# Order of the value products in an attention kernel: one burst of two parts behind the third product of the maxima

**Profile.** How to read it: one execution, slowest core, us unless ns; L and a number is a source line. 1 busy time by engine, 2 the same in 40 slices (tenths; PEclk the granted TensorE clock), 3 DMA queues, 4 the chain that set the end, 5 groups by cost and what they waited for, 6 DMA issues and landing times.

```text
span 144.5 us, 1963 instructions; the slowest of 8 cores (138.3 to 144.5 us)
## 1 busy us (share of the span) xinstructions
PE 113.1 (78%) x623; PEld 43.2 (30%) x623; DVE 100.5 (70%) x183; ACT 95.4 (66%) x131; POOL 67.6 (47%) x136
## 2 busy tenths in 40 slices
PE   6509999027998678987999999999939909688890
PEld 2104573001232122222332244455222203244450
DVE  5506543219799867885789957993599799789912
ACT  3000439801758979965999898985888599869630
POOL 8960261602223256663846271100899983797000
PEclk9975799965599999999999999999995985699999
DMA  3999999659499997895000000077000000000011
GB/s 81 141 182 211 275 202 187 165 179 306 170 307 156 146 123 122 267 354 203 6 1 1 1 5 1 6 278 308 0 2 0 0 0 0 0 5 0 0 73 73
DMA packets 8509, 16.39 MB, mean 113 GB/s; under 512 B 1284, under 2 KB 4756, under 8 KB 7732
## 3 DMA queue, kind: packets, MB, share of 16 engines
q1 hardware_dynamic: 7972, 15.49, 41.4%
q0 software_dynamic: 240, 0.66, 2.2%
q10 hardware_dynamic: 288, 0.13, 1.5%
HBM read 12.46 MB, written 0.52 MB: 90 GB/s over the span
## 4 chain that ended last, share of the span: by engine, by line
PE 39%; DMA 22%; DVE 13%; SPq 11%; ACT 5%; POOL 4%; issue 3%; DVEq 0%; ACTq 0%; POOLq 0%
DMA mb<-mask 9%; PE sm L321 8%; DMA q_rows<-max_row 7%; PE pv L350 7%; DMA k_rows<-probs 6%; PE st L334 6%; SPq L219 5%; PE st L516 4%; DVE negmax L630 4%; SPq L224 3%; PE misc L350 2%; PE misc L543 2%; DVE probs L787 2%; PE st L412 2%; PE sm L381 2%
## 5 line engine op out<-in xcount | busy, mean ns | idle before, releaser
L630 DVE TENSOR_REDUCE negmax<-sm 128x1 f32<-128x512 f32 x64 | 42.1, 685 | 14.1 <-PE sm L321 12.9
L893 ACT ACTIVATE probs<-st 128x1024 f32<-128x1024 f32 x32 | 32.5, 1024 | 8.1 <-PE st L334 7.4
L321 PE MATMUL sm<-k_rows,q_rows 128*128 128x512 bf16 x64 | 26.6, 424 | 8.9 <-DMA k_rows<-probs 6.4
L1063 POOL TENSOR_SCALAR raw<-raw,wstat 128x512 f32<-128x512 f32 x32 | 24.3, 774 | 8.1 <-DVE wstat L649 8.1
L334 PE MATMUL st<-q_rows,k_rows 128*128 128x512 bf16 x64 | 19.1, 381 | 3.7 <-DMA q_rows<-max_row 3.7
L412 PE MATMUL sm<-zeros 128*128 128x512 bf16 x37 | 14.0, 535 | 4.9 <-ACT probs L958 3.7
L873 ACT ACTIVATE spare<-raw 128x1024 bf16<-128x1024 f32 x11 | 11.5, 1049 | 9.5 <-DMA raw<-w 9.4
L1046 POOL CAST max_parts<-negmax 128x4 bf16<-128x4 f32 x16 | 3.0, 186 | 29.6 <-DVE negmax L630 29.6
L350 PE MATMUL pv<-probs,vone 128*32 128x256 f32 x192 | 14.7, 389 | 0.0
L321 PEld LDWEIGHTS sm<-k_rows,q_rows 128*128 128x128 bf16 x64 | 6.3, 100 | 27.0 <-DVE negmax L630 14.6
L306 PE MATMUL st<-xs,probs 128*128 128x512 f32 x16 | 10.0, 782 | 5.0 <-DMA probs<-wk 5.0
(11 more groups left out here) (158 smaller groups left out, 193.2 us busy)
## 6 DMA issues: line engine op xcount, KB each, us to landing
raw<-w SPq DMA_DIRECT2D x8, 1024.0 KB, 8.1
k_rows<-probs SPq DMA_DIRECT2D x11, 128.0 KB, 5.0
q_rows<-probs SPq DMA_DIRECT2D x8, 128.0 KB, 4.9
q_rows<-ln_g SPq DMA_DIRECT2D x1, 1024.0 KB, 5.4
k_rows<-ln_b SPq DMA_DIRECT2D x1, 1024.0 KB, 7.2
xs<-x SPq DMA_DIRECT2D x1, 512.0 KB, 6.3
q_rows<-probs POOLq DMA_DIRECT2D x4, 128.0 KB, 7.8
out<-raw SPq DMA_DIRECT2D x2, 256.0 KB, 2.0
```

What stands on the lines that cost most here:

```text
L321: pe.matmul(sm[:, i % 2], q_rows[:, o, hl, P * i:P * (i + 1)], k_rows[:, o, hl], start=True, stop=True).then_inc(sm_ready, 1)
L630: dve.tensor_reduce(negmax[:, head % 2, i:i + 1], sm[:, i % 2], AX, ALU.max, negate=True).then_inc(sm_read, 1)
L893: act.activation(probs[:, head % (2 * GH), 2 * half:2 * half + 2], st[:, 2 * half:2 * half + 2], ACT.Exp).then_inc(exp_done, 1)
L1063: pool.tensor_scalar(piece(i, n, p), piece(i, n, p), wstat[:, i, 2:3], ROUND, ALU.mult, ALU.add).then_inc(w_scaled[i], 1)
```

**Timings so far.**

| | before |
|---|---|
| median of 3 runs | 147.51 us (145.97 to 153.44) |
| profiled execution, span of the slowest core | 144.5 us (cores 138.3 to 144.5) |
| TensorE matmul busy | 113.1 us, 78% |
| VectorE busy | 100.5 us, 70% |
| ScalarE busy | 95.4 us, 66% |
| GpSimd busy | 67.6 us, 47% |
| row maxima, 64 reductions | 42.1 us, mean 685 ns |
| values products `pv`, 192 instructions | 14.7 us, mean 389 ns |
| chain of waits, largest shares | PE 39%, DMA 22%, DVE 13% |

**Computes.**

```python
Q, K, V = (proj(Wq), proj(Wk), proj(Wv))
att = jnp.einsum('bhqd,bhkd->bhqk', Q, K) * (1.0 / math.sqrt(Dh)) + b[0]
att = att * m + (1.0 - m) * NEG_INF
att = jax.nn.softmax(att, axis=-1)
y = jnp.einsum('bhqk,bhkd->bhqd', att, V)      # -> (B, C, T)
h = silu(bitlinear158(y, w1, b1))              # 512 -> 2048, quantised rows and weights
h = layer_norm(gelu(h), ln_g, ln_b)
return x + bitlinear158(h, w2, b2)             # 2048 -> 512
```

**Modification.** In the slots that don't open a group (4, 5, 6, 7, 9, 10 and 11) the first part of a key tile's values is no longer issued between products 0 and 1 of the maxima. It is issued right ahead of the second part, behind product 2 and `row_out` and ahead of product 3. Instructions, operands and their number stay as they are.

```diff
                     max_scores(slot + LAG, 0)
                     late = slot in VALUES_SLOT[TT::TT]
-                    if not late:
-                        group_values(0)
                     max_scores(slot + LAG, 1)
                     keys(slot, 0, 1)
 ...
                     max_scores(slot + LAG, 2)
                     if slot > -LAG:
                         row_out(slot + LAG - 1)
                     if not late:
+                        group_values(0)
                         group_values(1)
                     max_scores(slot + LAG, 3)
                     keys(slot, 2, 3)
```

**Estimate beforehand.** VectorE starving once a slot makes a loop through product 3's reduction the bound. Slots 9 to 11 (+0.25 us), 7 (+0.43) and 4 to 6 (up to 0.1 each) give about +0.7: 147.51 + 0.7 = 148.2 us, range 146.8 to 149.3.

**Effect.** The kernel now needs 1.1% more time.

Nine runs of the changed kernel have a median of 148.28 us (146.86 to 155.03), nine of the kernel before 147.08 us (145.97 to 155.63). The ratio, changed over before, is 1.0107 with a 95% interval of [1.0057, 1.0158]: about 1.6 us slower. The medians are those of all runs, so their quotient is not the ratio. A second comparison of the same two kernels gave 1.0053 [0.9996, 1.0111], about 0.8 us, which alone would not exclude a difference of nothing.

The account below looks back on a forecast made before the run.

Parts of the forecast that it names:

- A second part costs 0.43 us: On TensorE, a second part of the values right behind the first costs 1.07 - 0.64 = 0.43 us.
- TensorE alone would need 2.85 us a slot: Slots 9 to 11: by TensorE's issue order alone, a slot would take 2.85 us after the change, against about 3.08.
- The loop of 3.1 to 3.15 us: Per slot: 1.31 us to product 3, 0.43 until its reduction, 0.67 for it, hand-over, product 1, 0.66 to product 2.
- Slots 9 to 11 at +0.25 us: Slots 9 to 11 lose 0.03 to 0.08 us each; with shifts at entry and exit, +0.25 us.
- Slot 7 at +0.43 us: Slot 7: the first part, free ahead of a 1.40 us row DMA wait, now runs behind it: +0.43 us.
- Slots 4 to 6 at up to 0.1 us each, perhaps absorbed: Slots 4 to 6 lose up to 0.1 us each, which the wait for the row DMA may absorb.
- The rival, a saving of 0.23 us a slot up to 1.6 us: VectorE's queue covers the burst; seven slots save up to 0.23 us each, giving 145.9 us; no separate chance given.

**Why the prediction was right, and what in it was not.**

**The main cause.** The change made the kernel about 1% slower: by 1.07% [0.57, 1.58] in the first comparison (medians 148.28 against 147.08 us), by 0.53% [-0.04, 1.11] in the second. A slot is the stretch in which TensorE makes the four score products 0 to 3 of one head, whose row maxima VectorE takes. TensorE's work did not change; behind the double burst of values, product 3 is issued so late that VectorE runs dry once a slot, and a loop over three engines then sets the slot: from product 3 to its reduction 0.43 us, to GpSimd's split of the maxima 0.76, to the transpose of the split maxima 1.06, and over the burst to the next product 3 1.01, in sum 3.26 us, where a slot took 3.09. From slot 7 to slot 12 this costs 16.45 - 15.62 = 0.83 us on every core of the profile that no DMA disturbed. That product 3's reduction is in the loop was shown by reductions of half the width, with which the slot fell to 2.99 us; that GpSimd's split is in it, by a split of one operation in place of four, with which it fell to 3.16.

**The time.** 148.2 us was predicted and 148.28 measured, but from a median of 147.51; the kernel before had 147.08 beside the change. That the two agree within 0.1 us is luck. Forecast was +0.7 us; the first comparison says +1.6 [0.8, 2.3], the second +0.8 [-0.1, 1.6], and the slots from 7 on +0.83. Direction and size were right in the sum, a little low.

**A second part costs 0.43 us and TensorE alone would need 2.85 us a slot.** The burst was as forecast, 1.00 us from its start to product 3. That TensorE's own order was no longer what bound is shown by the half-width reductions: with all of TensorE's instructions, and all of ScalarE's, the slot took 2.99 us. The 2.85 itself was reached in no run.

**The loop of 3.1 to 3.15 us.** This is the step that missed. The forecast loop ran from product 3 over its reduction and product 1 to product 2 and the burst, and left out a third engine. GpSimd's split starts when that same reduction ends, takes 1.06 us until the transpose starts, and the burst stood behind the transpose in program order. That way round is 0.10 us longer. With the split cut to one operation (two of the three parts of the maxima left out) the forecast loop appeared, at 3.16 us; with the transpose moved behind the burst the slot was 3.18. The longer way could be read from the trace of before (core 1, slots 11 to 12), where only one part of the values stood between two transposes:

```profile
79.46 0.64 PE L350 MATMUL pv<-probs,vone 128*32 128x256 f32 x8
...
80.03 0.39 PE L321 MATMUL sm<-k_rows,q_rows 128*128 128x512 bf16 x1
...
80.46 2.53 DVE L630 TENSOR_REDUCE negmax<-sm 128x1 f32<-128x512 f32 x4
...
81.22 0.19 POOL L1046 CAST max_parts<-negmax 128x4 bf16<-128x4 f32 x1 [2.09 <-DVE negmax L630]
...
82.01 0.20 POOL L1052 TENSOR_TENSOR max_parts<-max_left,max_parts 128x4 bf16<-128x4 f32 x1
...
82.26 0.08 PEld L361 LDWEIGHTS misc<-ident_b,max_parts 128*12 128x12 bf16 x1 [0.32 <-POOL max_parts L1052]
```

From the transpose at 79.45 over product 3 (80.03), its reduction (80.46) and the split (81.22) to the next transpose at 82.27 these are 0.58 + 0.43 + 0.76 + 1.05 = 2.82 us, and the transpose starts 0.05 us after the split's last operation ends at 82.21. Where the slot had two parts apart, TensorE's own order took 3.09 us and covered this way. The second part of a burst adds its 0.43 us to the first link: 2.82 + 0.43 = 3.25 us, what was measured.

**Slots 9 to 11 at +0.25 us.** Measured +0.39 (12.80 to 13.19 us from slot 8 to 12, with the burst in these slots alone as with the whole change). With the split of one operation the same stretch took 13.01 us, +0.21: the forecast priced its own loop well (0.03 to 0.08 us a slot and the shifts at both ends; by its own 3.08 us the former should be 0.02 to 0.07), and the way over GpSimd adds the other 0.18.

**Slot 7 at +0.43 us.** 2.82 to 3.26 us from the transpose of slot 7 to that of slot 8, with the burst in slots 4 to 7 alone as with the whole change. This figure alone does not show the reason given, that the first part had been free ahead of a wait for the row DMA, as slot 11 to 12 grew as much without such a wait. What bears on it is the whole of slots 4 to 8 in the medians over the cores: 12.86 us before, and 13.09 in a kernel that is the same up to slot 8; 13.59 and 13.78 in two executions of the change, and 13.77 with the burst in slots 4 to 7 alone. Some 0.5 to 0.9 us are lost there, from one execution each.

**Slots 4 to 6 at up to 0.1 us each, perhaps absorbed.** Measured 0.16 us each for the steps 4 to 5 and 5 to 6 where no DMA is waited for. The step 6 to 7 fell from a median of 3.85 to 3.31 us, as the DMA wait there shrank. Over the eight cores, slots 4 to 7 took 10.03 us before and 10.18 after as medians, so most was absorbed in that execution; in a second one of the same kernel it was 10.52.

**The rival, a saving of 0.23 us a slot up to 1.6 us.** It would have needed VectorE's queue to cover the burst. VectorE idled 0.61 us a slot instead of 0.30.

**What stays open.** The ratio of 1.0107 stands for 1.6 us, of which the slots from 7 on show 0.83. With slots 4 to 7, the stretch from slot 4 to 12 grew from a median of 25.65 us to 26.78, and to 26.96 in a second execution, by 1.1 to 1.3 us, but there the row DMA is waited for and the medians of two executions of the same code differ by 0.2 us. Behind slot 12 there is nothing: from the last transpose to the end it was 58.70 us before and 58.67 after, as medians of the cores. Ahead of slot 7 the row DMA, which the program issues in turn with the weight loads, moves the transpose of slot 4 by 2 us or more between cores and executions (median 52.84 us before, 53.52 after, 54.53 with a kernel that is the same up to slot 8). Up to that transpose the change only takes one part of the values out of TensorE's order, so it is no likely source of a later start; no run here separates the two.

The Trainium skill ("Perfetto Trace Analysis", Identifying the Most-Contended Engine) says that matmul busy time is not a good measure of how close TensorE is to roofline. This trace agrees in so far as it did not tell the kernels apart: 113.1 and 113.0 us busy, for kernels 1% apart.

**What to carry to other kernels.**

Gathering small bursts of one engine into one large one can save that engine time only if its partners have enough queued to last through it; here, with two buffers and a consumer of 0.68 us a tile, a burst of 1.0 us emptied the queue, and nothing was saved. To price such a move, write down every way from the delayed instruction back to itself, over all engines, and add the links of each: the longest sum is the new period, and here it ran over GpSimd, at 46% the least busy of the four. Work that runs ahead of a known wait is free there and can cost its full length once it is moved behind it.

**What was not expected of the hardware.**

GpSimd's chain of four tiny operations (128x4 elements, 0.19 to 0.20 us each) took 1.00 us from the first start to the last end, 0.27 us from one start to the next, and 1.06 us until the transpose that waited for it. That is longer than a reduction of 128x512 elements at 0.68 us on VectorE. And halving the width of those reductions moved the link from a reduction's start to the split's by 0.27 us, from 0.76 to 0.49: a reduction of 256 columns took 0.42 us, not half of 0.68. With the split cut to its first operation, GpSimd was done 0.8 us earlier and the slot fell by only 0.10 us, as the next longest way round took over.
